# Second attention: key stacking ahead of an output addition, and token moments two steps ahead of their normalisation

**Trace summary.** One profiled execution on the slowest core, in us unless ns is written; L12 is line 12 of the kernel. 1 busy time (PEld: TensorE's weight loads), 2 busy tenths in 40 slices (PEclk: granted clock), 3 DMA queues, 4 the chain that ended last, 5 costly groups with the idle time before them and its releaser, 6 DMA issues. The chain is left out here.

```text
span 1505.5 us, 27866 instructions; the slowest of 8 cores (1501.9 to 1505.5 us)
## 1 busy us (share of the span) xinstructions
PE 1339.8 (89%) x10568; PEld 789.3 (52%) x10568; DVE 1062.9 (71%) x1779; ACT 721.9 (48%) x1095; POOL 941.1 (63%) x734
## 2 busy tenths in 40 slices
PE   3599999999999999999999999999997569996396
PEld 1255555555665555565555566555475245553164
DVE  4778888888779888778988867985346565662523
ACT  1044545454445554445654444555556456664032
POOL 1168888888779888777988767998543333320000
PEclk9599999999999999999999999999999679997598
DMA  4000110001000001000011000011131000000000
GB/s 114 6 7 21 35 27 21 21 25 37 21 22 21 21 26 36 21 22 21 21 25 37 21 21 22 21 24 46 29 103 55 0 1 2 2 1 2 0 1 8
DMA packets 19973, 36.38 MB, mean 24 GB/s; under 512 B 3904, under 2 KB 13824, under 8 KB 19456
## 3 DMA queue, kind: packets, MB, share of 16 engines
q1 hardware_dynamic: 19840, 34.59, 8.2%
HBM read 33.50 MB, written 0.52 MB: 23 GB/s over the span
## 5 line engine op out<-in xcount | busy, mean ns | idle before, releaser
L1392 POOL TENSOR_TENSOR area<-area 128x640 f32<-128x640 f32 (+5 forms) x256 | 338.8, 1350 | 2.9 <-ACT area L1088 2.7
L1599 DVE TENSOR_REDUCE mxs<-ms 128x2 f32<-128x1024 f32 (+3 forms) x283 | 237.2, 866 | 75.8 <-PE ms L512 70.4
L547 PE MATMUL st<-ops 64*128 64x512 f32 (+3 forms) x2304 | 276.3, 357 | 13.5 <-ACT area L1088 9.8
L1088 ACT ACTIVATE area<-st 128x1024 f32<-128x1024 f32 (+3 forms) x256 | 197.7, 805 | 186.0 <-PE st L547 103.0
L547 PEld LDWEIGHTS st<-ops 64*128 64x128 f32 x2304 | 195.9, 185 | 137.5 <-issue 109.7
L1509 DVE TENSOR_TENSOR extra<-ms,area 128x1024 f32<-128x1024 f32 x128 | 153.8, 1222 | 71.3 <-PE ms L483 70.9
L573 PE MATMUL av<-area 128*64 128x512 f32 (+3 forms) x1024 | 196.9, 498 | 0.0
L1392 POOL TENSOR_TENSOR area<-area,p_more 128x768 f32<-128x768 f32 (+3 forms) x128 | 175.9, 1394 | 1.7 <-ACT p_more L1088 1.6
L1344 POOL TENSOR_TENSOR rstd<-var,neghalf 128x4 f32<-128x4 f32 (+3 forms) x29 | 33.7, 1163 | 197.3 <-DVE var L1526 184.4
L1008 ACT ACTIVATE ops<-area 128x1024 fp32r<-128x1024 f32 x96 | 101.5, 1057 | 107.1 <-DVE area L1509 77.3
L1599 DVE TENSOR_REDUCE mxs<-st 128x2 f32<-128x1024 f32 (+2 forms) x101 | 121.2, 1205 | 39.1 <-PE st L504 22.7
(11 more groups left out here) (202 smaller groups left out, 2353.7 us busy)
## 6 DMA issues: line engine op xcount, KB each, us to landing
area<-inverse SPq DMA_DIRECT2D x64, 256.0 KB, 3.9
area<-wmoe SPq DMA_DIRECT2D x8, 514.0 KB, 13.2
w<-wl SPq DMA_DIRECT2D x32, 128.0 KB, 2.4
w<-wl SPq DMA_DIRECT2D x32, 64.0 KB, 1.9
rows<-area SPq DMA_DIRECT2D x128, 2.0 KB
area<-late SPq DMA_DIRECT2D x1, 1622.5 KB, 9.3
x_all<-x_in SPq DMA_DIRECT2D x1, 1536.0 KB, 15.2
area<-rope SPq DMA_DIRECT2D x1, 1024.0 KB, 11.8
```

What stands on the lines that cost most here:

```text
L547: last[h] = nc.tensor.matmul(st_pair[c][:, h, a - c * CH:CH], k[r], q[r, a:z], start=(kt == 0 and n == 0), stop=(n == len(products) - 1), ...
L1088: nc.scalar.activation(p0[(TILES * g + kt) % SPARE][:, :, a:z], st_pair[c][:, :, a - c * CH:CH], ACT.Exp, scale=SCALE0).then_inc(exps, 1)
L1392: done = nc.gpsimd.tensor_tensor(total[:, cols], total[:, cols], this[:, cols], ALU.add)
L1599: last = nc.vector.tensor_reduce(columns[:, c if i >= 4 else 2, :, i], source[:, :, off:off + width], AX.X, ALU.max)
```

**Timings so far.**

- median of 3 runs: 1507.15 us (1506.81 to 1531.26)
- profiled execution: 1507.26 us, span 1505.5 us on the slowest core
- spans of the 8 cores: 1501.9 to 1505.5 us
- busy: PE, PEld, DVE, ACT, POOL: 89%, 52%, 71%, 48%, 63%
- the stretch 1169 to 1177 us: PE, DVE, ACT, POOL busy: 0.23, 0.00, 2.81, 5.11 us of 8.00
- the stretch 1265 to 1309 us (one stage): PE, DVE, ACT, POOL busy: 39.98, 26.15, 29.11, 15.87 us of 44.00

**Reference program.**

```python
x = L0_attn_x                                  # (4, 1024, 128) f32: B = 4 batches, 8 tiles of 128 tokens each
x = x + _layernorm(_L0_attn_ref(_layernorm(x), ...))     # causal, 16 heads of 64, rotary
x = x + _layernorm(_L0_ffn_ref(_layernorm(x), ...))      # 128 -> 384 -> 128; its last addition is "add_down"
x = x + _layernorm(_L1_attn_ref(_layernorm(x), ...))     # the second attention: 16 heads of 8
x = x + _layernorm(_L1_ffn_ref(_layernorm(x), ...))      # 4 x 4 attention, 8 experts, top 2

def _L1_attn_ref(x, w_qkv, b_qkv, w_o, b_o):
    qkv = jnp.einsum('bld,ed->ble', x, w_qkv) + b_qkv
    attn = jax.nn.softmax(jnp.einsum('blhc,bmhc->bhlm', q, k) * SCALE, axis=-1)
    heads = jnp.einsum('bhlm,bmhc->blhc', attn, v).reshape(b, l, d)
    return jnp.einsum('bld,ed->ble', heads, w_o) + b_o + x
```

**Modification.** On GpSimd in stage -1 the first two groups of keys (four halves) are stacked ahead of the last feed-forward output's addition; only the roots and shifts of that output stay where they were. On VectorE the token moments are split from the token scalings: in stage -1 the moments move to step 14, with the scalings still at the end of the stage; in stage 0 the moments stay in step 2 and the scalings move to step 4. The order of GpSimd's roots among its other work stays as it was.

```diff
-            def add_down(b):
-                roots_and_shifts(TILES)
+            def add_down(b, known=False):
+                if not known:
+                    roots_and_shifts(TILES)
                 pool.wait_ge(down_read, b + 1)
                 x = x_all[:, b * TILES:(b + 1) * TILES, :]
                 nc.gpsimd.tensor_tensor(x, x, y[:], ALU.add).then_inc(ffn_added, 1)
...
-            add_down(B - 1)
+            roots_and_shifts(TILES)
...
                 if front:
                     stack_keys(b + 1, 1)
+                    if b < 0:
+                        add_down(B - 1, known=True)
...
             def tokens(n):
 
                 b = n % B
-                if n >= B:
-                    dve.wait_ge(ffn_added, b + 1)
-                normalise(TILES, lambda i: x_all[:, b * TILES + i, :], lambda i: xn[:, n % 2, i, :], normal)
+                normalise(TILES, lambda i: x_all[:, b * TILES + i, :], lambda i: xn[:, n % 2, i, :], normal, known=True)
+
+            def tokens_moments(n):
+                dve.wait_ge(ffn_added, n % B + 1)
+                moments(TILES, lambda i: x_all[:, n % B * TILES + i, :])
...
-                    if 0 <= b < B - 3 and s == OUTPUTS1_AT:
+                    if 0 <= b < B - 3 and s == OUTPUTS1_AT or b < 0 and s == STEPS1 - 2:
+                        tokens_moments(B + b + 3)
+                    if 0 <= b < B - 3 and s == OUTPUTS1_AT + 2:
                         tokens(B + b + 3)
```

**After the run.** The edit saved 0.85% of the run time.

The changed kernel takes 1494.66 us (median of 8 runs) against 1507.74 us for the kernel before (8 runs). The ratio is 0.9915, 95% interval 0.9895 to 0.9934: 13.1 us, or 0.85%, faster.

What follows compares the result with a forecast made beforehand. The prediction took TensorE at the second attention's head to be held by a relay ending in GpSimd's second key stacking, and in stage 0 by VectorE's scalings chain. Sum: 1507 - 8 - 1 - 3 = 1495 us, range 1490 to 1501.

Steps and rivals of the forecast that it cites:

- The main cause, first half: Head of the second attention: four key stackings moved into GpSimd's wait for ScalarE's outputs let TensorE start 8 us earlier.
- What holds TensorE then: After the early stacking: VectorE's query stacking, 2.82 us, stretched to four times 1.3 us, ends near 1168.6; TensorE starts near 1168.7.
- The clock, 1 us at the head of stage -1: Behind TensorE's wait there: granted clock 0.50 after the idle time; a shorter gap should give back about 1 us.
- The main cause, second half: Stage 0, TensorE's 5.13 us wait: moments split from scalings, scalings ending earlier and maxima already read save 3 us.
- two maxima at 1 us: Stage 0: two maxima already read when the second scalings end, about 1 us each, part of the 3 us.
- The 1.2 us of the earlier scalings: Stage 0: second scalings end near 1235 instead of 1236.4, counted as 1.2 us earlier, part of the 3 us.
- The rival of a slower kernel: Earlier GpSimd queries and keys slow both scaling groups; ScalarE's masking wait absorbs the first shift: about 1509 us; no separate chance.

**Why the prediction was right, and which terms were off.**

The forecast was 1495 us, range 1490 to 1501; measured were 1494.66 us. The total is right, but by luck: of its three terms only one had its size, and the errors of the others cancelled. The two causes it named, a wait ahead of the first row maxima and one in stage 0, were both real and independent: the two parts of the change, each run alone, have ratios whose product is 0.9913, against 0.9915 for the whole. Times of stretches here are medians of the eight cores of one execution.

- **The main cause, first half: GpSimd's first key stackings came out of the queue behind an addition that waited for ScalarE.** The prediction said 8 us. TensorE's idle time ahead of its first products for the row maxima fell from 15.70 to 8.10 us. Counted from the last key projection ahead of that wait, the first of these products came 7.6 us earlier (17.6 to 10.0 us) and the first scores, with which stage 0 begins, 7.4 us earlier (59.1 to 51.7): the stretch between, a relay of TensorE and VectorE, shifted whole. With the stacking moved alone the kernel took 1499.98 against 1506.94 us, ratio 0.9949.
- **What holds TensorE then.** The prediction named VectorE's query additions, stretched from 2.82 to about 5.2 us by GpSimd's. They took 5.77 us, and TensorE's wait is now ended by them: the 0.6 us above the 5.2 are most of what the term lacks to its 8. With GpSimd made to wait for them they took 2.82 us again, and the first product for the maxima came at 9.7 instead of 10.0 us: the collision is real, and costs almost nothing against doing the work in turn. The Trainium skill, "SBUF — State Buffer", section "SBUF: two separate sides", says that VectorE's instructions in a two-port mode, or with two SBUF inputs against a GpSimd instruction that reads SBUF, and GpSimd's instructions take a shared pair of ports in turn, each holding it for a whole instruction. The trace agrees as far as it goes: additions with two inputs stretched beside GpSimd's, and eight `bn_stats`, with one input, took 1.64 us on their own and 1.63 us beside the stackings. Scalings stretched too (eight took 2.14 us alone, 8.34 and 5.94 us beside GpSimd's work); that they run in a two-port mode no run here shows.
- **The clock, 1 us at the head of stage -1: this step failed.** The prediction expected about 1 us back from a clock that would fall less in a shorter wait. It read 0.50 as the clock behind the wait, but that window, 1169 to 1177 us, lies within it; in the 8 us behind the old wait the clock was 0.65. Behind the shorter wait it was no higher: 0.61 in the window of the wait and 0.54 in the 8 us behind it. From the first product for the maxima to the first scores it is 41.5 us before and 41.7 after. Nothing came back here.
- **The main cause, second half: the two steps between moments and scalings in stage 0.** The prediction said 3 us; stage 0 shrank by 7.3 us (52.7 to 45.4). The mechanism was right: VectorE's scalings had to wait for roots that GpSimd makes only behind its fourth key stacking, and the maxima stood behind those scalings. The term was mis-sized. The prediction counted 1.2 us for scalings that end earlier and two maxima at 1 us. But four maxima are read ahead, and with them TensorE goes on through scores, weighing and a key projection: when VectorE is free again TensorE stands behind weighing step 6 instead of 4. Two steps of about 2.4 us make 4.8 us. A further 1.1 to 1.3 us goes with the clock, which fell to 0.57 in the window of the old 5 us wait and stays at 1.00 without it: before, the first weighing behind the wait took 1.08 us, after 0.65. That this whole remainder is the clock was not tested by itself.
- **The 1.2 us of the earlier scalings held for the profiled core, and not for most others.** Counted from the first scores, the second scalings end at 18.75 us before and 17.57 after in the medians. On the profiled core and one more of the kernel before, GpSimd's own queue set the fourth key stacking; there the scalings end at 18.75 us, against 17.6 on the cores that projected the first keys equally fast after the change: that is the 1.2 us. On the five cores on which this projection took 3.3 us or more the fourth stacking waited for ScalarE's split of the keys, and the change gains only about 0.2 us (18.7 to 19.1 before, 18.5 to 18.6 after). The median comes out at 1.2 us because six cores instead of three ran the projection in 1.98 us, which is luck; why there were more is open. On cores of the same kind the whole of stage 0 gained 5.9 to 6.5 us, and not 7.3.
- **What in that part counts.** With stage 0's moments put back beside their scalings, stage 0 took 51.3 us and VectorE waited 8.15 us for the roots (7.5 us on the median core). With only stage -1's put back it took 46.6. With stage 0's put back but GpSimd's roots ahead of the stackings the wait was 1.83 us and stage 0 took 47.3 us. So the distance of two steps hides a wait that GpSimd's order makes; the move in stage -1 adds 1.2 us to it (46.6 to 45.4). By itself, beside the early stacking, it shows nothing: on cores of the same kind stage 0 takes 51.3 or 52.7 us with or without it.
- **The rival of a slower kernel did not come.** It let GpSimd's queries and keys fall on both groups of eight scalings, 6.2 us more for each. The first group ran beside query additions and took 5.3 us in the median, less than the 8.34 us before; the second took 2.14 us, as before, since GpSimd had done its four stackings by then.
- **Behind stage 0** the median core took 235.4 instead of 233.7 us. The prediction left this stretch out. Other kernels of this study took about 233.7 or about 235 us there, with the same instructions. About 1 us of it lies between the heads of batch 2 and those of batch 3: in the changed kernel this took 24.3 to 24.5 us on six cores and 23.4 on two; from 1347 to 1351 us the granted clock was 0.72 on one of the long cores and 0.97 on one of the short ones. In the kernel before, two of eight cores were long there. On the profiled core 3 the stretch took 243.8 us, at a lower clock behind the second attention. What sets the clock at these places stays open.

The clock's 1 us that never came, the 4.3 us too little for stage 0, the 0.6 us too much in the first term and the 1.7 us behind the stage all but cancelled: 7.4 + 7.3 - 1.7 = 13.0 us against the forecast of 12.

**What to carry to other kernels.**

An engine's queue is in order: look in its timeline for work whose inputs are long ready and that stands behind one waiting for another engine, and move it into that wait; it is worth what the next releaser leaves, here 7.6 of 15.7 us. When a helper engine's small result (roots) comes late because of its place in the order, either move it in that queue or put independent work between request and use; price the latter by how many steps of the main engine the work let through carries, and not by its own duration. Before counting on an overlap of VectorE's additions or scalings with GpSimd's, look whether they stretch side by side: here four of VectorE's additions and two of GpSimd's took as long together as one after the other.

**What the runs showed of the hardware that was not expected.**

- Overlapping the two engines' additions bought nothing: VectorE's four 32-partition additions took 5.77 us beside GpSimd's and 2.82 us ahead of them, and TensorE could start 10.0 us behind its last projection in the one case and 9.7 us in the other.
- Halving TensorE's idle time from 15.7 to 8.1 us did not keep its granted clock: 0.54 in the window behind it, no higher than before (0.65). Cutting a wait from 5.1 to 1.0 us did: 1.00 instead of 0.57.
- Stage 0's first four key products took 1.98 us on some cores and 3.1 to 3.7 us on others in the same execution (granted clock of the window 1.00 against 0.81), and moved its length by about 1 us.
- In one execution two cores of eight, both of one die, needed 10 us longer for the same last 360 products, at a granted clock of 0.72 instead of 0.81, with the first 1256 us like the others'.
